# Six of 99 weight units loaded by two DMAs of 120 and 8 partitions

## The edit

A unit u with u % 16 == 8 (8, 24, 40, 56, 72 and 88) is loaded by two DMAs, one of partitions 0 to 119 and one of partitions 120 to 127. Both add to the same semaphore, so the expected count of that buffer rises by 32 for such a unit.

```diff
+SPLIT_EVERY, SPLIT_ROWS = 16, 120
+
+
+def in_two(u):
+
+    return u % SPLIT_EVERY == SPLIT_EVERY // 2
+
+
 def raw_loads(u):
 
-    return sum(raw_slot(v) == raw_slot(u) for v in range(u + 1))
+    return sum((2 if in_two(v) else 1) for v in range(u + 1) if raw_slot(v) == raw_slot(u))
...
                 src = emb[u] if u < E_UNITS else w_proj[u - E_UNITS]
-                sp.dma_start(raw_of(u)[:, 0:width(u)], src[:, 0:width(u)]).then_inc(raw_loaded[raw_slot(u)], 16)
+                for rows in ((slice(0, SPLIT_ROWS), slice(SPLIT_ROWS, P)) if in_two(u) else (slice(0, P),)):
+                    sp.dma_start(raw_of(u)[rows, 0:width(u)], src[rows, 0:width(u)])\
+                        .then_inc(raw_loaded[raw_slot(u)], 16)
```

## What the kernel has to compute

```python
mask = (sequence_ids != 0)[..., None]                       # 1024 x 200
gathered = item_embeddings[jnp.clip(sequence_ids - 1, 0)]   # table 12500 x 512
seq_emb = jnp.where(mask, gathered, 0.0)
pooled = seq_emb.sum(axis=1) / jnp.maximum(mask.sum(axis=1), 1)
user_rep = pooled @ W_rec.T + b_rec
retrieved = item_embeddings[retrieved_indices].mean(axis=1) # 1024 x 50
gate = sigmoid(concat([user_rep, retrieved]) @ gate_W.T + gate_b)
fused = gate * user_rep + (1.0 - gate) * retrieved
logits = fused @ proj_W.T + proj_b                          # 1024 x 12500
```

## Where the time went without the edit

| | before |
|---|---|
| time, median of three runs | 203.87 us (203.72 to 230.15) |
| time of the profiled execution | 203.73 us |
| its span on the slowest core | 201.9 us (201.3 to 201.9 over the cores) |
| TensorE busy | 195.4 us (97%) |
| VectorE busy | 163.9 us (81%) |
| ScalarE busy | 159.3 us (79%) |
| granted TensorE clock | 0.998 to 1.0 |
| moved by DMA | 61.38 MB, mean 304 GB/s |

### One profiled run, no edit

One profiled execution on the slowest core, in us unless ns is written; L12 is line 12 of the kernel. 1 busy time (PEld: TensorE's weight loads), 2 busy tenths in 40 slices (PEclk: granted clock), 3 DMA queues, 4 the chain that ended last, 5 costly groups with the idle time before them and its releaser, 6 DMA issues.

```text
span 201.9 us, 2985 instructions; the slowest of 8 cores (201.3 to 201.9 us)
## 1 busy us (share of the span) xinstructions
PE 195.4 (97%) x1104; PEld 156.1 (77%) x1104; DVE 163.9 (81%) x219; ACT 159.3 (79%) x218; POOL 1.4 (1%) x9
## 2 busy tenths in 40 slices
PE   7988899999999999999999999999999999999993
PEld 2476768788888888888888889878788787878883
DVE  5999988988899779987778554887888888887870
ACT  4999989977777789967777357588989898898871
POOL 2000000000000000000000000000000000000000
PEclk9999999999999999999999999999999999999999
DMA  3999999999999999999999999999999999999733
GB/s 44 314 312 308 332 318 340 316 344 320 357 306 314 310 342 312 333 335 328 317 326 314 345 330 322 330 330 308 327 308 333 338 291 304 277 321 289 304 134 125
DMA packets 17207, 61.38 MB, mean 304 GB/s; under 512 B 2172, under 2 KB 2831, under 8 KB 16936
## 3 DMA queue, kind: packets, MB, share of 16 engines
q1 hardware_dynamic: 15006, 54.63, 85.5%
q10 hardware_dynamic: 2186, 6.55, 8.1%
HBM read 54.70 MB, written 6.48 MB: 303 GB/s over the span
## 4 chain that ended last, share of the span: by engine, by line
PE 86%; DVE 9%; issue 1%; DMA 1%; ACT 0%; DVEq 0%
PE psum L740 44%; PE psum L869 12%; PE psum L873 11%; PE psum L870 11%; DVE lo_word L561 4%; DVE hi_word L551 3%; PE psum L852 2%; PE psum L841 2%; PE psum L729 2%; DVE lo_word L577 2%; DMA raw_ids<-ids 1%; PE psum L764 1%; PE psum L827 0%; PE psum L826 0%; PE psum L835 0%
## 5 line engine op out<-in xcount | busy, mean ns | idle before, releaser
L595 DVE TENSOR_TENSOR low<-raw,high 128x1024 fp32r<-128x1024 f32 x81 | 98.8, 1221 | 7.7 <-ACT high L383 6.9
L383 ACT ACTIVATE high<-raw 128x1024 fp32r<-128x1024 f32 x81 | 85.9, 1060 | 22.3 <-PE psum L740 15.5
L740 PE MATMUL psum<-high,weight 128*128 128x512 f32 x196 | 53.0, 390 | 0.2 <-DVE weight L582 0.2
L740 PE MATMUL psum<-low,weight 128*128 128x512 f32 x196 | 52.7, 389 | 0.0
L740 PEld LDWEIGHTS psum<-high,weight 128*128 128x128 f32 x196 | 36.6, 188 | 8.1 <-ACT counts L352 0.7
L740 PEld LDWEIGHTS psum<-low,weight 128*128 128x128 f32 x196 | 36.8, 188 | 7.7
L869 PE MATMUL psum<-high,weight 128*128 128x512 f32 (+1 forms) x100 | 39.2, 392 | 0.0
L873 PE MATMUL psum<-high,weight 128*128 128x512 f32 (+1 forms) x100 | 38.5, 385 | 0.0
L870 PE MATMUL psum<-low,weight 128*128 128x512 f32 (+1 forms) x100 | 38.5, 385 | 0.0
L595 DVE TENSOR_TENSOR low<-raw_extra,high 128x1024 fp32r<-128x1024 f32 (+1 forms) x18 | 20.7, 1155 | 5.8 <-ACT high L383 5.4
L589 DVE CAST weight<-counts 128x256 fp32r<-128x256 uint8 x47 | 13.6, 290 | 11.2 <-ACT high L383 11.0
(11 more groups left out here) (77 smaller groups left out, 87.7 us busy)
## 6 DMA issues: line engine op xcount, KB each, us to landing
raw<-emb SPq DMA_DIRECT2D x49, 512.0 KB, 15.6
raw<-w_proj SPq DMA_DIRECT2D x32, 512.0 KB, 20.4
raw_extra<-w_proj SPq DMA_DIRECT2D x16, 512.0 KB, 19.0
logits<-stage ACTq DMA_DIRECT2D x11, 512.0 KB, 9.1
wgate_sb<-w_gate SPq DMA_DIRECT2D x1, 2048.0 KB, 20.7
wrec_sb<-w_rec SPq DMA_DIRECT2D x1, 1024.0 KB, 23.1
logits<-stage ACTq DMA_DIRECT2D x2, 256.0 KB, 2.2
raw_extra<-w_proj SPq DMA_DIRECT2D x2, 212.0 KB, 23.8
```

The source lines that it names most:

```text
L383: nc.scalar.activation(high[:, u % PARTS, 0:width(u)], raw_of(u)[:, 0:width(u)], ACT.Copy).then_inc(high_ready, 1)
L595: nc.vector.tensor_tensor(low[:, u % PARTS, 0:width(u)], raw_of(u)[:, 0:width(u)], high[:, u % PARTS, 0:width(u)].bitcast(F32), ALU.subtract)\
L740: last = nc.tensor.matmul(to, weight[:, u % PARTS, t, which, :], part[:, u % PARTS, t * HID:(t + 1) * HID], start=tile == 0 and part is hi ...
```

## Expected

The prediction took TensorE, busy without a pause at one matmul per 0.217 us, to bound the kernel. From 203.87 us it took 0.1 us for earlier landings and added nothing for six small DMAs: about 203.8 us, range 202.9 to 205.0 us.

## Measured

Change in run time: +1.8%.

The kernel with the change takes 207.47 us in the median of four runs (206.71 to 208.57), against 203.72 and 203.87 us before (the two 230 us executions of the kernel before were disturbed and are left out of the comparison). The ratio is 1.0176 with a 95% interval of 1.0152 to 1.0199: about 3.6 us slower.

The account below looks back on a forecast made before the run.

Parts of the forecast that it names:

- a full queue is not a late one: Projection: DMA shares are 0.98 to 1.01, yet ScalarE waits only 1.4 us for landed units, 7.6 us for TensorE.
- the cost of the six added DMAs: Load queue: six small DMAs join a queue issued far ahead of need; the sum gives them no time.
- The time from issue to landing: Projection: a unit lands 20.4 us after its issue, given as support for loads being issued far ahead of need.
- The gain that it allowed: Six of 99 units: less load on the last DMA engine; of 1.4 us of waits, 0 to 0.3 us counts.
- The way to a slower end: 120-partition DMAs spread worse; all six twice as long, no slack: 10 us later, 213.9 us; over 2% slower: 0.05.

## Review

### Why the prediction was wrong

It forecast 203.8 us, no change, in a range of 202.9 to 205.0 us. Measured were 207.47 us, 1.8% slower. The main cause: cutting the units by partitions made the loads land later, by 3.3 us at the last unit, in a kernel whose loads had only 1.0 us of lead left there. (A unit has landed when the last of its DMA engines is done; its lead is the time from there to ScalarE's copy of it; the 1.0 us is the smallest among the last nine units, in the mean of the cores.) From 178 us on ScalarE on the slowest core waited for landings, 7.1 us in all against 1.4 us before, and TensorE, which had run without a pause, was busy for only 8.45 of the 10 us from 180 to 190. That the landings set the time shows core by core in the eleven traces of this case: every core whose last unit landed before 195 us took 201.3 to 202.0 us, and every one whose last unit landed after 196 us ended 5.6 to 7.0 us behind that landing.

The forecast had given 0.92 to a time within 2% of the kernel before. It came in at 1.8%, but that is luck: it was the size of the delay that kept it there, and the prediction had no delay in it.

**The step that failed: "a full queue is not a late one".** The prediction saw DMA engines that were full all the time and TensorE that never waited, took from a wait of only 1.4 us that the loads were ahead of need, and so put the cost of the six added DMAs at nothing. They cost 3.6 us. That the wait was small is right; what it meant was misread. All three of those waits lay between 189 and 194 us, on the last units. The lead of the units fell from 24 us at unit 57 to 1.9 us at the last. A small wait at the very end of a queue that has been full throughout says here that the lead has just run out, and that a further delay of the queue goes into the time. Runs with the lead taken away show it: when 2 MB were loaded in addition, the kernel before the change went from 203.58 to 205.73 us, and the one with the change to 211.07 us.

**The time from issue to landing was taken for lead.** A unit landed 20.4 us after its issue, and the prediction read this as issued far ahead of need. It is the time that the unit spends in the queue and on the way, and no lead. With the change it rose to 23.1 us, and the lead fell at the same time.

**The gain that it allowed, 0 to 0.3 us from the last engine's relief, was none.** The first of a unit's sixteen increments did come earlier, by up to 5 us, but that was one engine; the second already came later than before, and a unit is complete with the last. With the DMA of 120 partitions alone, which relieves one engine and loads nothing more on the others, the last unit landed at 191.4 us, against 188.1 us when six units were cut by columns.

**The way to a slower end was named, and priced wrongly.** The prediction's other side was that DMAs of 120 partitions spread worse over the engines, at up to 10 us if all six took twice as long, and it gave little weight to it. In kind this came near. In size the last unit landed 3.3 us later, not 10. While one of the split units landed, for about six microseconds, nearly all packets took 200 to 330 ns, where most had taken 159; these were not the unit's own alone, which has 128 rows, but 305 in five microseconds on one core. Behind it packets were faster than before, and the bytes were made up: in the mean of the cores 325 GB/s from 55 to 67 us, before 322. Over the whole kernel a packet of the load queue took 208.6 ns in the mean, not 206.4. What stayed was that the last engines of a unit came later: with 120 partitions alone the median increment of the last unit came no later than with the cut by columns (184.7 and 184.8 us), the last one 3.3 us later. How the slow packets leave those engines behind, no run shows.

What in the cut does it: not that there are two DMAs (cut by columns, with 128 partitions in each, packets were as before and the last unit landed at 188.1 us; cut into 96 and 32 partitions, with as many DMAs, it landed 1.6 us later), and not only uneven engines (with 96 and 32 partitions the sixteen engines carry the same bytes, and 52% of the packets were slow, over 200 ns, in 50 to 60 us). With the lead taken away that even cut cost 3.6 us and an extra row on eight engines without any cut 1.7 us; the change, which has both, cost 5.3 us. Each of the three is uncertain by about 1 us, and the extra rows were run on another chip and were 0.2 MB more to load, so how the loss divides between the two is not settled. Cutting by columns was not run with the lead taken away.

How much of the delay shows in the time depends on the lead that the loads happen to have. In a later series of runs, where they came earlier (192.0 us for the last unit in the traced execution, not 196.3 us), the same change cost 0.4%, 204.30 against 203.58 us.

### What to carry to other kernels

Where the DMA engines are full to the end, do not ask how long an engine waited for loads, but how much lead each unit had when it landed, and whether that lead grows or shrinks: here it shrank from 24 us to 2 us behind an unbroken row of matmuls. In such a queue leave transfers at all 128 partitions; a piece that has to be cut is better cut by columns than by partitions: with partitions the last unit landed 1.6 us later (96 and 32) or more. And relieving one of sixteen engines helps only if that one ends the landings.

### What the runs showed of the hardware that was not expected

- A DMA of 120 partitions slowed the packets of the others that were in flight: 305 of 325 packets took 200 to 330 ns in five microseconds, and only one took about 159 ns, as 246 of 324 had before. Units cut into 96 and 32 partitions, on 16 engines each, did so too (share of packets over 200 ns in 50 to 60 us 0.52, before the change 0.15). Added DMAs of 8 partitions and 2 KB each did not (0.16), and neither did units cut by columns (0.14).
- Behind such a stretch the queue made the bytes up: 406 GB/s in 61 to 64 us, where it had 326 before, with hardly a long packet. That is no rate of the change alone; the same core of the kernel before reaches 406 GB/s from 141 to 144 us. Where the long packets went, no run here tells.
- An engine that gets fewer rows runs ahead and stays ahead: from unit 25 to unit 73 the distance of the first and the last increment of a unit grew from 7.3 to 15.0 us, where before the change it was 4.0 and 4.7 us. Without the earliest of the sixteen it is 4.1 and 8.5 us. The early one shows in the runs in which, by the counts of increments, one engine has no row of the split units (with 120 partitions alone 7.6 and 13.4 us), and not with 96 and 32 partitions (4.7 and 6.3 us).
- The loads of one and the same kernel need not land alike: the change's last unit landed at 196.3 us in one trace and at 192.0 us in another, of a later series, with all four times of the first series above all ten of the second. The kernel before can hide this, since its time was 203.87 and 203.58 us beside them.
